# Row sums of the norm as products of 64 channels by 64 tokens, in two banks

**Trace summary.** How to read it: one execution, slowest core, us unless ns; L and a number is a source line. 1 busy time by engine, 2 the same in 40 slices (tenths; PEclk the granted TensorE clock), 3 DMA queues, 4 the chain that set the end, 5 groups by cost and what they waited for, 6 DMA issues and landing times. The chain is left out here.

```text
span 3352.8 us, 79869 instructions
## 1 busy us (share of the span) xinstructions
PE 3202.8 (96%) x27988; PEld 1738.4 (52%) x27988; DVE 2744.2 (82%) x4063; ACT 1928.7 (58%) x2938; POOL 918.5 (27%) x683
## 2 busy tenths in 40 slices
PE   7878878999999999999999999999999999999997
PEld 5656644555555555555555555555555555555553
DVE  8998997888888888888888888888888888888877
ACT  7898885555555555555555555555555555555556
POOL 7788822111111111111111211121112111111114
PEclk9999989999999999999999999999999999999998
DMA  2222143223323232234222423342223323332202
GB/s 81 61 79 70 46 156 99 82 81 90 119 83 83 89 120 83 83 89 120 83 83 83 127 83 83 83 127 83 83 83 114 95 80 80 114 95 83 70 28 101
DMA packets 141143, 299.51 MB, mean 89 GB/s; under 512 B 15008, under 2 KB 60704, under 8 KB 131872
## 3 DMA queue, kind: packets, MB, share of 16 engines
q1 hardware_dynamic: 138912, 290.44, 29.5%
q0 software_dynamic: 2176, 8.39, 0.8%
HBM read 247.93 MB, written 50.86 MB: 89 GB/s over the span
## 5 line engine op out<-in xcount | busy, mean ns | idle before, releaser
L786 PE MATMUL bank<-work 128*128 128x512 f16 x7680 | 1712.7, 379 | 0.0
L786 PEld LDWEIGHTS bank<-work 128*128 128x128 f16 x7680 | 736.5, 98 | 860.0 <-issue 1.6
L1051 DVE SCALAR_TENSOR_TENSOR work<-bank,cw,work 128x488 f32<-128x488 f32 (+2 forms) x1152 | 840.9, 730 | 201.6 <-ACT work L934 136.4
L834 PE MATMUL bank<-work 128*128 128x512 f16 x3120 | 706.2, 379 | 0.0
L939 ACT ACTIVATE work<-work 128x512 f32<-128x512 f32 x384 | 241.5, 629 | 723.9 <-DVE work L1051 723.4
L272 POOL TENSOR_TENSOR work<-work 128x896 f16<-128x896 f32 x72 | 162.5, 2258 | 1757.4 <-ACT work L267 1757.4
L934 ACT ACTIVATE work<-bank,cb,cw 128x512 f32<-128x512 f32 x384 | 297.3, 774 | 559.5 <-PE bank L786 559.5
L834 PEld LDWEIGHTS bank<-work 128*128 128x128 f16 x3120 | 305.6, 98 | 326.0 <-issue 1.6
L1064 DVE TENSOR_TENSOR_SCAN work<-work,eye 128x512 f32<-128x512 f32 x256 | 410.1, 1623 | 0.0
L1034 DVE SCALAR_TENSOR_TENSOR acc<-bank,work,acc 128x512 f32 (+1 forms) x260 | 194.2, 747 | 208.6 <-PE bank L834 208.3
L405 POOL TENSOR_TENSOR work<-work,small 128x1024 f32<-128x1024 f32 x128 | 242.6, 1897 | 58.1 <-DVE small L394 57.8
(11 more groups left out here) (150 smaller groups left out, 3363.9 us busy)
## 6 DMA issues: line engine op xcount, KB each, us to landing
work<-in_w_all SPq DMA_DIRECT2D x154, 448.0 KB, 4.5
work<-xt SPq DMA_DIRECT2D x64, 1024.0 KB, 4.8
work<-da SPq DMA_DIRECT2D x128, 512.0 KB, 6.9
w_split<-work SPq DMA_DIRECT2D x72, 320.0 KB, 7.1
work<-w_split SPq DMA_DIRECT2D x24, 512.0 KB, 4.3
wo_split<-work SPq DMA_DIRECT2D x72, 128.0 KB, 7.4
acc<-in_x SPq DMA_DIRECT2D x32, 256.0 KB, 3.1
work<-w_split SPq DMA_DIRECT2D x8, 1024.0 KB, 5.9
```

What stands on the lines that cost most here:

```text
L786: mm = pe.matmul(b[:, :], w_g[:, w_part, n, k, :], xT[:, par, x_part, k, :], start=s == 0, stop=s == len(steps) - 1)
L834: mm = pe.matmul(bank[6 + q % 2][:, :], yn[:, y_part, t, q * P:(q + 1) * P], w_o[:, w_part, t, :], start=s == 0, stop=s == len(steps) - 1)
L1051: dve.scalar_tensor_tensor(out=o[:, :, s:], in0=h[:, :, 0:SEQ - s], scalar=cw[:, bass.ds(i, 1), tap], in1=o[:, :, s:], op0=ALU.mult, op1=A ...
```

**Old kernel.**

| | before |
|---|---|
| time, median of 3 runs | 3357.9 us (3356.06 to 3358.88) |
| the profiled execution's own time | 3354.55 us |
| its span in the profile | 3352.8 us |
| PE busy | 3202.8 us (96%) |
| DVE busy | 2744.2 us (82%) |
| ACT busy | 1928.7 us (58%) |
| POOL busy | 918.5 us (27%) |
| granted TensorE clock, mean | 0.987 of full speed |

**Reference program.**

```python
y = jnp.moveaxis(ys, 0, 1) + x * D[None, None, :, None]
yg = y.reshape(B, L, G, GROUP_SIZE)
var = jnp.mean(yg * yg, axis=-1, keepdims=True)
yn = (yg * lax.rsqrt(var + EPS)).reshape(B, L, I) * norm_weight
yn = yn * jax.nn.silu(gate)
out = jnp.einsum('bli,di->bld', yn, out_proj_w)
```

**Change tried.** Each product of 128 channels by 128 tokens becomes four of 64 by 64. The two halves of the tokens go to the two halves of the output partitions; the two halves of the channels go to bank 5 and bank 7. `mean_square` scales bank 5 and adds epsilon as before, and a second VectorE operation, which waits for the first, adds the scaled sums of bank 7. The semaphore `c_rms` counts two in place of one, and its waiters wait for the second. In the tail, the second to fourth output product wait for it as well, since they write the bank that holds the sums. `sem_inc(stand, 1)` is an instruction of its own that holds a wait.

```diff
--- before.py
+++ after.py
@@ -758,7 +758,7 @@
         c_conv = signal("c_conv", 3 * CT)
         c_yadd = signal("c_yadd", 4)
         c_yn = signal("c_yn", 1)
-        c_rms = signal("c_rms", 1)
+        c_rms = signal("c_rms", 2)
         c_r = signal("c_r", 1)
         c_acc = signal("c_acc", 4)
         c_scan = signal("c_scan", 4)
@@ -811,17 +811,29 @@
 
         def norm_sums(pe, it):
             pe.wait_ge(c_ssum.sem, c_ssum.at(it, 2))
+            pe.sem_inc(stand, 1)
             pe.wait_ge(c_ysc.sem, c_ysc.at(it, 1))
+            pe.sem_inc(stand, 1)
             for q in range(4):
-                mm = pe.matmul(bank[5][:, q:q + 1], sq[:, q * P:(q + 1) * P], ones[:, 0:1], start=True, stop=True)
+                for m in range(2):
+                    for c in range(2):
+                        tok, ch = slice(64 * m, 64 * m + 64), slice(64 * c, 64 * c + 64)
+                        mm = pe.matmul(bank[5 + 2 * c][tok, q:q + 1], sq[ch, q * P + 64 * m:q * P + 64 * m + 64],
+                                       ones[ch, 0:1], start=True, stop=True)
             mm.then_inc(c_norm.sem, 1)
 
         def norm_sums_of_tiles(pe, it):
             pe.wait_ge(c_sq.sem, c_sq.at(it, 1))
+            pe.sem_inc(stand, 1)
             pe.wait_ge(c_ysc.sem, c_ysc.at(it, 1))
+            pe.sem_inc(stand, 1)
             for q in range(4):
                 for t in range(4):
-                    mm = pe.matmul(bank[5][:, q:q + 1], y[:, t, q * P:(q + 1) * P], ones[:, 0:1], start=t == 0, stop=t == 3)
+                    for m in range(2):
+                        for c in range(2):
+                            tok, ch = slice(64 * m, 64 * m + 64), slice(64 * c, 64 * c + 64)
+                            mm = pe.matmul(bank[5 + 2 * c][tok, q:q + 1], y[ch, t, q * P + 64 * m:q * P + 64 * m + 64],
+                                           ones[ch, 0:1], start=t == 0, stop=t == 3)
             mm.then_inc(c_norm.sem, 1)
 
         def out_product(pe, it, q):
@@ -851,7 +863,7 @@
             if t == 0:
                 pe.wait_ge(c_yadd.sem, c_yadd.at(it, 2))
             elif t == 1:
-                pe.wait_ge(c_rms.sem, c_rms.at(it, 1))
+                pe.wait_ge(c_rms.sem, c_rms.at(it, 2))
             else:
                 pe.wait_ge(c_dtx.sem, c_dtx.at(it, t - 1))
             for q in range(4):
@@ -1021,6 +1033,10 @@
         def mean_square(dve, it):
             dve.wait_ge(c_norm.sem, c_norm.at(it, 1))
             dve.tensor_scalar(ms, bank[5][:, 0:4], 1.0 / 512, EPS, ALU.mult, ALU.add).then_inc(c_rms.sem, 1)
+            dve.wait_ge(c_rms.sem, c_rms.at(it, 1))
+            dve.sem_inc(stand, 1)
+            dve.scalar_tensor_tensor(out=ms, in0=bank[7][:, 0:4], scalar=1.0 / 512, in1=ms, op0=ALU.mult, op1=ALU.add) \
+                .then_inc(c_rms.sem, 1)
 
         def row_scale(dve, it):
             dve.wait_ge(c_r.sem, c_r.at(it, 1))
@@ -1113,7 +1129,7 @@
             pool.tensor_tensor(y[:, 0:2, :], y[:, 0:2, :], y[:, 2:4, :], ALU.add).then_inc(c_ssum.sem, 1)
             pool.wait_ge(c_ssum.sem, c_ssum.at(it, 1))
             pool.tensor_tensor(sq, y[:, 0, :], y[:, 1, :], ALU.add).then_inc(c_ssum.sem, 1)
-            pool.wait_ge(c_rms.sem, c_rms.at(it, 1))
+            pool.wait_ge(c_rms.sem, c_rms.at(it, 2))
             pool.tensor_tensor(rr, ms, half_neg[:, :], ALU.pow).then_inc(c_r.sem, 1)
 
         def c_pool_group(pool, g):
@@ -1549,7 +1565,7 @@
             pool.memset(d_zero, 0.0).then_inc(d_z.sem, 1)
             pool.wait_ge(d_z.sem, 1)
             d_pool(pool, 0)
-            pool.wait_ge(c_rms.sem, c_rms.at(G * TILES, 1))
+            pool.wait_ge(c_rms.sem, c_rms.at(G * TILES, 2))
             pool.tensor_tensor(rr, ms, half_neg[:, :], ALU.pow).then_inc(c_r.sem, 1)
             d_pool(pool, 1)
 
@@ -1800,7 +1816,9 @@
             total_square(pe, G * TILES)
             norm_sums_of_tiles(pe, G * TILES)
             d_pe_logits(pe, 0, first=True)
-            for q in range(4):
+            out_product(pe, G * TILES, 0)
+            pe.wait_ge(c_rms.sem, c_rms.at(G * TILES, 2))
+            for q in range(1, 4):
                 out_product(pe, G * TILES, q)
             pe.wait_ge(c_acc.sem, c_acc.at(G * TILES, 4))
 
```

**Predicted.** The prediction took TensorE as almost gapless, with VectorE's chain setting even turns. Over 32 turns of each kind, +9.6 and -9.6 us cancel and the tail may give back 1 us: 3357 us, range 3348 to 3365.

**Outcome.** About level: a run takes 0.23% more time than it did.

The changed kernel takes 3365.05 us (median of 11 runs, 3359.67 to 3366.77) against 3356.06 us for the kernel before on the same chip. The ratio is 1.0023, with a 95% interval of 1.0014 to 1.0032: slower by 4.7 to 10.7 us. The profiled execution took 3365.48 us, its span is 3363.8 us.

What follows compares the result with a forecast made beforehand.

Steps and rivals of the forecast that it cites:

- Turns alternate: Third channel tile's transposes (L858): even turns start them at once after silu, so VectorE sets the time; odd turns have 0.78 us slack.
- VectorE's chain grows by 0.3 us: Between sums and convolution: the added operation takes 0.15 us and waits 0.15 us more for the one before it.
- TensorE saves 0.25 to 0.35 us a turn: Norm sums on TensorE's path: eight passes busy 0.95 us become 32 passes of 64x64 tiles, about 0.58 us.
- The two kinds of turn cancel: Over 32 turns of each kind, even turns lose and odd turns gain about 0.3 us: +9.6 and -9.6 us, nothing.
- The tail gives back 1 us: One-time tail: 64 products in place of 16, more passes but faster ones, may give back 1 us.
- The slower side: Semaphore operations on TensorE and VectorE cost too: saving 0.15, delay 0.4, 32 times 0.25 us gives 3366 us; slower 0.21.
- the likeliest case: Whole kernel: odd turns' saving and even turns' delay, about 0.3 us each, cancel; 3357 us, within 0.2% at 0.52.

**Why the kernel got slower, and where the prediction missed.**

The main cause of the measured outcome: VectorE's second operation, put directly behind the one whose result it needs, makes VectorE's chain 0.49 us longer in every even turn of seven groups, and in these turns that chain (convolution, then ScalarE's silu, then TensorE's transposes) sets the time. That operation alone, in the kernel before, took 3370.78 against 3356.77 us; the change without it took 3351.1 us. TensorE's saving is real but small and reaches the end only in odd turns and in the last group.

Point by point, the prediction and what was found:

- Turns alternate, and the third transposes of an even turn wait for VectorE and ScalarE while the odd turn has slack. Right. The even turn went from 42.34 to 42.83 us and the odd one from 42.47 to 42.33, and with TensorE's part of the change alone the even turn stayed at 42.34.
- VectorE's chain grows by 0.3 us. This term was mis-sized: it grew by 0.49 in even turns (the convolution follows the first operation after 0.56 us, before after 0.07). The forecast added one duration of 0.15 and one wait of 0.15. These two are there: the second operation starts 0.31 us after the first. But behind it the convolution starts only after a further 0.25 us in an even turn and 0.11 in an odd one, where it had followed the first operation after 0.07, and the forecast priced nothing there. This is the step that failed first: the chain's cost was taken as duration and wait, without the distance to what follows. With the second operation moved behind the three convolution operations, the even turn took 42.40 us.
- TensorE saves 0.25 to 0.35 us a turn. Also mis-sized: the odd turn gained 0.14. Two steps failed. The sums' busy time of 0.95 us includes the end of the last product, which overlaps the next work; from start to next start the block took 0.81 us, and takes 0.57 to 0.58 now, so 0.24 is saved. And the two semaphore operations give back 0.08 to 0.09 us of it; the forecast named them on the slower side only. Alone in the kernel before they cost 5.4 us (3362.19 us, ratio 1.0016).
- The two kinds of turn cancel, +9.6 and -9.6 us. This fell with the two sizes: 0.49 against 0.14 for 28 turns of each kind is 28 x 0.35 = 9.8 us. That it is 28 and not 32 was missed too: in the last group, where the three operations of a convolution take 2.27 us in even turns too, the third transposes wait for silu in neither kind of turn (42.05 us for even and odd turns alike), and all of its turns gained about 0.1.
- The tail gives back 1 us. Right in sign, too small: the end of the kernel is 2.9 us shorter, and 2.3 of them are the sums over four tiles, which take 4.21 us in place of 6.53 from start to next start. The forecast had faster passes, not the clock: the old 32 passes ran at a granted clock of 0.53 and took 204 ns each, twice their time in the turns.
- The slower side was named with a saving of 0.15 and a delay of 0.4 us, giving 3366 us. That is nearly what happened (0.14 and 0.49), and the time came out at 3365.05. That the total agrees so closely is in part luck: 28 turns of each kind with 0.35 us between cost and saving make 9.8 us and not the 8 of that case, and about 0.8 us came back in the last group and 2.9 at the end. The mechanism was read rightly from the profile, and the likeliest case was put at the wrong sizes; the range ended at 3365, just under the result.

That 64 passes of 64x64 tiles overlap could be read from the trace of before, where they take 1.10 us from start to next start, 17 ns each; the changed sums take 0.57 us for 32 passes, 18 ns each. By the Trainium skill, "TensorEngine Tiling (Array Packing)", section "Tiling Modes", the array holds four independent tiles of 64x64. The trace agrees in so far as such a pass is much cheaper than one of 128x128, which took 0.81 / 8, about 100 ns; but that is a factor of over five, so four tiles side by side are not shown to be all of it.

In "VectorE: DVE Perf Modes", section "The DRAIN you can't avoid", the Trainium skill states, from eight copies in a row, that a semaphore after each of them costs nothing over one after the last. These runs differ for tiny operations that wait for one another: two operations of 4 columns with a wait between them start 0.31 us apart, and with the convolution between them each takes 0.06 to 0.07 us of the chain; the measurement decides. The 0.49 us of the even turn fell to 0.06 by that move alone.

What stays open: why the convolution starts 0.25 us behind the second operation in even turns of the first seven groups and 0.11 to 0.12 us behind it in odd turns. Being the first turn of a pass of the loop isn't enough: in the last group, which VectorE runs in a loop of its own with the group's number fixed, even turns show 0.12 us as well. In the same even turns of the first seven groups the three operations of a convolution take 2.48 us against 2.27 in all others, without the change too, so the two may have one cause; no run varied it.

**What to carry to other kernels.**

A tiny operation costs its engine's chain not its duration but the distance to its neighbours: here 0.07 us between independent work, and 0.36 (odd turns) to 0.49 us (even turns) directly behind the operation it depends on. Before adding one, find a place a few operations later where its input is long ready and its result not yet needed. And read a block's cost from its start to the start of what follows, not from its busy time; then ask, turn by turn, which engine's chain sets the time there, since a saving on one engine and a cost on another don't cancel in turns of different kinds.

**What the runs showed of the hardware.**

- The wait ahead of a dependent VectorE operation of 4 columns was 0.15 to 0.16 us (10.4 us over 65 instances), but it was only a part of the 0.36 (odd) to 0.49 us (even) that the pair cost the chain.
- Two semaphore operations with waits in TensorE's queue cost 0.08 us where the transposes ahead of them had followed the products without a wait, and 0.23 us where the transposes had themselves waited. In the last group, where nothing had waited, they cost 0.11 us in odd turns and 0.2 in even ones (42.05 became 42.16 and 42.22 to 42.27).
- A float32 pass over a 64x64 tile took the same 17 to 18 ns of TensorE's time with 1 moving column as with 64, so narrower moving data brought nothing there.
- In the tail, the 128 passes without a loop were interrupted for 1.67 us ("issue") after 114 of them, in the changed kernel; with the second operation left out for 1.53 us and with it behind the convolution for 1.81 us, at the same pass. Over the stop the granted clock was 0.50 to 0.57. The cause wasn't tried.
- The start of the first turn moved between 538.5 and 544.0 us from trace to trace with the same code ahead of it, and the timed medians didn't follow it. A difference of a few microseconds between two single traces has to be placed before it is explained.
